# A graph network on one core: every third chunk's sources picked on TensorE, in the scores and in the message-passing edges

**Trace summary.** The page is one execution under the profiler, slowest core; times in us unless marked ns, Lnnn a source line. Parts: engine busy times, 40 slices in busy tenths (PEclk is TensorE's granted clock), DMA queues, the critical chain, the costliest instruction groups (busy, mean ns, idle before and its releaser), DMA issues. The chain is left out here.

```text
span 5909.6 us, 73675 instructions
## 1 busy us (share of the span) xinstructions
PE 4326.9 (73%) x27126; PEld 2051.1 (35%) x27126; DVE 2869.8 (49%) x5516; ACT 1286.1 (22%) x2284; POOL 3067.4 (52%) x3110
## 2 busy tenths in 40 slices
PE   4366625777785787696578696499995969789696
PEld 3123213333233343233244233133333434434343
DVE  7011133445653444664344564588883535345353
ACT  0011100333650233561133463111110000000000
POOL 0777514663232665122666122676625767657674
PEclk9866756898895898896788797699997979889797
DMA  4122212332210333120233221222212424234241
GB/s 120 35 48 45 41 17 37 59 65 44 66 60 13 63 61 61 46 75 16 51 65 59 42 76 39 40 49 48 47 31 66 99 63 99 61 82 97 65 102 38
DMA packets 684759, 338.51 MB, mean 57 GB/s; under 512 B 520522, under 2 KB 608165, under 8 KB 682869
## 3 DMA queue, kind: packets, MB, share of 16 engines
q1 hardware_dynamic: 590612, 284.89, 19.3%
q0 software_dynamic: 93792, 48.96, 6.8%
HBM read 220.46 MB, written 105.43 MB: 55 GB/s over the span
## 5 line engine op out<-in xcount | busy, mean ns | idle before, releaser
L2441 PE MATMUL tag_hop_ps_p<-tag_hop_mask,tag_pick_table 125*128 125x512 bf16 x4368 | 983.8, 381 | 154.3 <-DVE tag_hop_mask L2380 154.3
L1011 POOL DMA_INDIRECT gat_scores_rows<-node_table,src_ids x912 | 866.2, 950 | 419.9 <-issue 272.5
L2357 POOL DMA_INDIRECT tag_hop_rows<-node_table,src_ids x832 | 856.9, 1030 | 359.0 <-issue 259.5
L2441 PEld LDWEIGHTS tag_hop_ps_p<-tag_hop_mask,tag_pick_table 125*128 125x128 bf16 x4368 | 424.7, 98 | 675.3 <-issue 207.2
L1077 PE MATMUL gat_scores_ps_p<-gat_scores_mask,gat_scores_table 125*128 125x512 bf16 x1512 | 456.9, 464 | 237.0 <-DVE gat_scores_mask L1139 237.0
L1629 POOL TENSOR_TENSOR gat_messages_weighted<-gat_messages_wide,gat_messages_y 128x512 f32<-128x512 f32 x156 | 198.2, 1270 | 803.9 <-ACT gat_messages_wide L1586 803.9
L1964 POOL DMA_INDIRECT equi_edges_rows<-node_table,src_ids x416 | 409.4, 984 | 181.7 <-issue 123.3
L588 POOL DMA_INDIRECT mp_edges_rows<-node_table,src_ids x416 | 394.6, 949 | 126.6 <-issue 126.6
L1028 ACT ACTIVATE gat_scores_bent<-gat_scores_ps_u,gat_scores_bsum 128x512 f32<-128x512 f32 x624 | 377.5, 688 | 375.6 <-PE gat_scores_ps_u L1090 375.6
L454 POOL DMA_INDIRECT starts_dram<-h_self_nodes,first_edge x125 | 120.1, 961 | 611.5 <-DVEq L61 574.9
L1533 DVE TENSOR_TENSOR gat_messages_weighted<-gat_messages_ps_a,gat_messages_y 128x512 f32<-128x512 f32 x468 | 310.1, 683 | 253.8 <-PE gat_messages_ps_a L1471 246.5
(11 more groups left out here) (500 smaller groups left out, 6549.3 us busy)
## 6 DMA issues: line engine op xcount, KB each, us to landing
tag_hop_plc<-place_natural SPq DMA_DIRECT2D x52, 512.0 KB
sums_dram<-tag_hop_ob SPq DMA_DIRECT2D x104, 256.0 KB, 2.2
tag_hop_grp<-group_natural SPq DMA_DIRECT2D x52, 500.0 KB
gat_sums<-gat_messages_ob SPq DMA_DIRECT2D x78, 320.0 KB, 2.2
gat_scores_starts<-starts_dram SPq DMA_DIRECT2D x78, 256.0 KB
gat_values<-gat_scores_xs SPq DMA_DIRECT2D x78, 256.0 KB, 4.7
gat_messages_values<-gat_values SPq DMA_DIRECT2D x78, 256.0 KB
gat_scores_rows<-node_table,src_ids POOLq DMA_INDIRECT x912
```

The lines of the kernel that those rows point to most:

```text
L1011: pool.indirect_dma_start(rows[x % DEEP][:, r, :], None, m.table, bass.IndirectOffsetOnAxis(ap=m.src[:, c * T + r:c * T + r + 1], axis=0))\
L2357: pool.indirect_dma_start(rows[i % 2][:, r, :], None, m.table, bass.IndirectOffsetOnAxis(ap=m.src[:, 2 * i * T + r:2 * i * T + r + 1], axi ...
L2441: last = pe.matmul(ps_p[:, q, :], table[:, v, b * 128:(b + 1) * 128], mask[b][:, q, :], start=(b == 0 and v == 0), stop=(b == G1 - 1 and v ...
```

**Timings so far.**

| what | value |
|---|---|
| time, median of 3 runs | 5875.82 us |
| the profiled execution: its time, its span | 5911.37 us, 5909.6 us |
| PE busy | 4326.9 us (73%) |
| GpSimd (POOL) busy | 3067.4 us (52%) |
| VectorE (DVE) busy | 2869.8 us (49%) |
| gathers of the three score passes | 912, first and last start 977.9 and 3283.3 us |
| gathers of the message pass | 416, first and last start 182.6 and 702.7 us |
| granted TensorE clock, 300 to 400 us (message pass) | 0.70 |
| granted TensorE clock, 1178.6 to 1250 us (scores) | 0.93 |

**Reference program.**

```python
def _L0_gnn_ref(x, degrees, edge_features, W1m, b1m, W2m, b2m, W1u, b1u, W2u, b2u, edge_index):
    src, dst = edge_index[0], edge_index[1]
    msg_in = jnp.concatenate([x[dst], x[src], edge_features], axis=-1)
    msgs = mlp2(msg_in, W1m, b1m, W2m, b2m)              # relu(h @ W1 + b1) @ W2 + b2
    agg = jax.ops.segment_sum(msgs, dst, num_segments=x.shape[0])
    return mlp2(jnp.concatenate([x, agg], axis=-1), W1u, b1u, W2u, b2u)

def gatv2_layer(x, Wl, bl, Wr, br, att, bias, src, dst, n):   # three times, H = 8, C = 32
    xl = (x @ Wl + bl).reshape(n, H, C)
    xr = (x @ Wr + br).reshape(n, H, C)
    e = jax.nn.leaky_relu(xl[src] + xr[dst], NEG_SLOPE)
    logits = jnp.einsum('ehc,hc->eh', e, att)
    ...                                                   # softmax over the edges of a target
    out = jax.ops.segment_sum(xl[src] * alpha[:, :, None], dst, num_segments=n)
    return out.mean(axis=1) + bias
```

**Modification.** Both passes pick every third chunk (nine chunks, 36 picks of a quarter chunk) and gather the other seventeen. Two picks fall into every third turn. In the scores the load of the groups is split from that of the places, and groups are issued for the pick after the next instead of the next. The message pass gets the table, the masks (two sets), the picks and the selects, with four picks ahead of the first turn; the links for later picks are loaded on SP after the turn's store and load. Its hidden product and its message product are split into matmuls of 32 rows by 64 columns and 128 by 64. The diff, cut to its core:

```diff
+PERIOD = 3
+
+
+def turn_of_pick(n):
+
+    return PERIOD * (n // Q - 1) + min(n % Q, PERIOD - 1)
@@ -515,14 +523,23 @@
 
 def mp_edges_step(nc, m):
 
+    gathered = [c for c in range(C) if c % PERIOD]
+    PICKS = Q * len(range(0, C, PERIOD))
+    LEAD = Q
+
+    def picks(t):
+        return [n for n in range(LEAD, PICKS) if turn_of_pick(n) == t]
...
+        table = sb("table", [PN, 3, NB * D], BF16)
+        grp = [sb(f"grp{k}", [PN, FW], F16) for k in range(2)]
+        plc = [sb(f"plc{k}", [128, FW], BF16) for k in range(2)]
+        mask = [[sb(f"mask{k}_{b}", [PN, FW], BF16) for b in range(G1)] for k in range(2)]
+        prod = sb("prod", [128, Q, FW])
+        rest = sb("rest", [PN, BN * D])
+        ps_p = [ps(f"p{k}", [128, FW]) for k in range(2)]
...
+            def load_links(n):
+                c, q, k = PERIOD * (n // Q), n % Q, n % 2
+                after(sp, s["mask_made"], (n - 1) * G1)
+                sp.dma_start(grp[k][:, :], m.grp_n[c, q, :].partition_broadcast(PN)).then_inc(s[f"groups_loaded{k}"], 16)
+                after(sp, s["selected"], n - 1)
+                sp.dma_start(plc[k][:, :], m.plc_n[c, q, :].partition_broadcast(128)).then_inc(s[f"places_loaded{k}"], 16)
+
+            for n in range(2):
+                load_links(n)
             load(0)
             sp.wait_ge(s["w_zeroed"], 1)
...
             load(1)
             load(2)
+            for n in range(2, LEAD + 4):
+                load_links(n)
             for c in range(C):
                 sp.wait_ge(s["sums_copied"], c + 1)
                 sp.dma_start(m.sums_chunks[c], ob[c % 2][:, :]).then_inc(s[f"sums_stored{c % 2}"], 16)
                 if c + DEEP < C:
                     load(c + DEEP)
+                for n in picks(c):
+                    if n + 4 < PICKS:
+                        load_links(n + 4)
...
-            for c in range(C):
-                after(pool, s["src_turned"], c - DEEP + 1)
+            for x, c in enumerate(gathered):
+                if x >= DEEP:
+                    pool.wait_ge(s["src_turned"], gathered[x - DEEP] + 1)
                 for r in range(R):
-                    pool.indirect_dma_start(rows[c % DEEP][:, r, :], None, m.table,
+                    pool.indirect_dma_start(rows[x % DEEP][:, r, :], None, m.table,
                                             bass.IndirectOffsetOnAxis(ap=m.src[:, c * T + r:c * T + r + 1], axis=0))\
-                        .then_inc(s[f"src_rows{c % DEEP}"], 16)
+                        .then_inc(s[f"src_rows{x % DEEP}"], 16)
...
         def _(pe):
-            pe.wait_ge(s["w_loaded"], 16 * n_w)
+            def pick(n, groups):
+                for b in groups:
+                    pe.wait_ge(s["mask_made"], n * G1 + b + 1)
+                    if b == 0:
+                        after(pe, s["selected"], n - 1)
+                    for v in range(3):
+                        last = pe.matmul(ps_p[n % 2][:, :], table[:, v, b * 128:(b + 1) * 128], mask[n % 2][b][:, :],
+                                         start=(b == 0 and v == 0), stop=(b == G1 - 1 and v == 2))
+                    if b == G1 - 1:
+                        last.then_inc(s["picked"], 1)
             def take_in(c):
                 k = c % DEEP
-                pe.wait_ge(s[f"src_rows{k}"], 16 * T * (c // DEEP + 1))
-                after(pe, s["src_copied"], c)
-                for g in range(G):
-                    last = pe.transpose(ps_xs[:, g, :], rows[k][:, g * Q:(g + 1) * Q, :].rearrange("p q f -> p (q f)"), m.ident[:, :])
+                if c % PERIOD == 0:
+                    pe.wait_ge(s["selected"], Q * (c // PERIOD + 1))
+                    after(pe, s["src_copied"], c)
+                    for q in range(Q):
+                        last = pe.matmul(ps_xs[32 * q:32 * q + 32, :, :], m.stack[:, :], prod[:, q, :], start=True, stop=True)
+                else:
+                    x = gathered.index(c)
+                    pe.wait_ge(s[f"src_rows{x % DEEP}"], 16 * T * (x // DEEP + 1))
+                    after(pe, s["src_copied"], c)
+                    for g in range(G):
+                        last = pe.transpose(ps_xs[:, g, :], rows[x % DEEP][:, g * Q:(g + 1) * Q, :].rearrange("p q f -> p (q f)"),
+                                            m.ident[:, :])
                 last.then_inc(s["src_turned"], 1)
...
+                for w, x in ((w1s, xs), (w1d, xd)):
+                    for q in range(Q):
+                        p, at, rows_q = q // 2, 64 * (q % 2), slice(32 * q, 32 * q + 32)
+                        pe.matmul(ps_u[at:at + 64, p, :], w[rows_q, p, at:at + 64], x[c % 2][rows_q, :, :],
+                                  start=(w is w1s), stop=False)
                 for p in range(2):
-                    pe.matmul(ps_u[:, p, :], w1s[:, p, :], xs[c % 2][:, :, :], start=True, stop=False)
-                    pe.matmul(ps_u[:, p, :], w1d[:, p, :], xd[c % 2][:, :, :], start=False, stop=False)
-                    last = pe.matmul(ps_u[:, p, :], w1e[:, p, :], ef[k][:, :, :], start=False, stop=True)
+                    last = pe.matmul(ps_u[:, p, :], w1e[32 * p:32 * p + 32, p, :], ef[k][32 * p:32 * p + 32, :, :],
+                                     start=False, stop=True)
                 last.then_inc(s["u_made"], 1)
             def messages(c):
                 pe.wait_ge(s["hidden_ready"], c + 1)
                 after(pe, s["msg_ready"], c)
-                pe.matmul(ps_m[:, :], w2[:, 0, :], hid[c % 2][:, 0, :], start=True, stop=False)
-                pe.matmul(ps_m[:, :], w2[:, 1, :], hid[c % 2][:, 1, :], start=False, stop=True).then_inc(s["msg_made"], 1)
+                for p in range(2):
+                    last = pe.matmul(ps_m[64 * p:64 * p + 64, :], w2[:, p, 64 * p:64 * p + 64], hid[c % 2][:, p, :], start=True, stop=True)
+                last.then_inc(s["msg_made"], 1)
...
+            pe.wait_ge(s["table_made"], 1)
+            for n in range(LEAD):
+                pick(n, range(G1))
+            pe.wait_ge(s["w_loaded"], 16 * n_w)
             for t in range(C + 2):
                 if 0 <= t - 2 < C:
                     messages(t - 2)
+                if picks(t):
+                    pick(picks(t)[0], range(0, 4))
                 if t < C:
                     take_in(t)
                 if 0 <= t - 1 < C:
                     hidden(t - 1)
+                for n in picks(t):
+                    pick(n, range(4 if n == picks(t)[0] else 0, G1))
                 if 0 <= t - 2 < C:
                     sums(t - 2)
 
...
+            def make_masks(i):
+                dve.wait_ge(s[f"groups_loaded{i % 2}"], 16 * (i // 2 + 1))
+                after(dve, s["picked"], i - 1)
+                for b in range(G1):
+                    dve.tensor_scalar(mask[i % 2][b][:, :], grp[i % 2][:, :], m.groups[:, b:b + 1], None, ALU.is_equal)\
+                       .then_inc(s["mask_made"], 1)
+
+            def select(i):
+                q, k = i % Q, i % 2
+                dve.wait_ge(s[f"places_loaded{k}"], 16 * (i // 2 + 1))
+                if i >= Q:
+                    dve.wait_ge(s["src_turned"], PERIOD * (i // Q - 1) + 1)
+                dve.wait_ge(s["picked"], i + 1)
+                dve.scalar_tensor_tensor(prod[:, q, :], plc[k][:, :], m.place[:, 0:1], ps_p[k][:, :],
+                                         ALU.is_equal, ALU.mult).then_inc(s["selected"], 1)
...
+            make_masks(0)
+            for i in range(Q):
+                make_masks(i + 1)
+                select(i)
...
                     after(dve, s["sums_turned"], c - 1)
                     after(dve, s["msg_scanned"], c)
                     scan_groups(dve, m, sc[c % 2], msg[c % 2], sc[1 - c % 2], c).then_inc(s["msg_scanned"], 1)
+                for i in picks(t):
+                    if i + 1 < PICKS:
+                        make_masks(i + 1)
+                    select(i)
...
-PERIOD = 4
...
+
+    def picks(t):
+        return [n for n in range(LEAD, PICKS) if turn_of_pick(n) - 1 == t]
...
-            def load_links(n):
+            def load_groups(n):
+                after(sp, s["mask_made"], (n - 1) * G1)
+                sp.dma_start(grp[n % 2][:, :], m.grp_n[PERIOD * (n // Q), n % Q, :].partition_broadcast(PN))                  .then_inc(s[f"groups_loaded{n % 2}"], 16)
+
+            def load_places(n):
                 c, q, k = PERIOD * (n // Q), n % Q, n % 2
-                after(sp, s["mask_made"], (n - 1) * G1)
-                sp.dma_start(grp[k][:, :], m.grp_n[c, q, :].partition_broadcast(PN)).then_inc(s[f"groups_loaded{k}"], 16)
                 after(sp, s["selected"], n - 1)
                 sp.dma_start(plc[k][:, :], m.plc_n[c, q, :].partition_broadcast(128)).then_inc(s[f"places_loaded{k}"], 16)
 
             for n in range(2):
-                load_links(n)
+                load_groups(n)
+                load_places(n)
...
             for n in range(2, LEAD + 1):
-                load_links(n)
+                load_groups(n)
```

(41 more changed lines are left out.)

**After the run.** Run time went up by 1.2%.

The kernel got slower: 5949.14 us (median of 4 runs, 5941.88 to 5954.33), ratio 1.0117 to the kernel before (5881.69 us, median of the 4 runs compared with it), 95% interval 1.0091 to 1.0143. With the old message pass put back alone the kernel took 5857.18 us. So the message pass lost 92 us, and the scores gained about 18 us against the kernel before in the runs of that experiment (5875.65 us).

A forecast was written before the change was run, and what follows sets the result against it. It took the scores to be held by a chain crossing the load queue and the message pass to be bound by gathers. Scores minus 130 us and message pass plus 70 gave 5815 us, range 5680 to 5930.

The forecast's parts named there:

- the scores term: Scores stages: turns 1.7 us shorter, over 26 turns and three layers, making the kernel 130 us faster.
- The cause of the slowdown: Message pass: group rows queued behind the store of the sums and next loads close one loop of 19 to 23 us.
- that term: Message-passing stage: the new loop against 20 us a chunk, plus picks ahead of the first turn, 70 us slower.
- The loop: Message pass: pick, hidden product, message, scan, sums and load in sequence, 19 to 23 us against 20.
- A third part: Message pass: four picks ahead of the first turn add about 25 us.
- The new turn: Scores: a turn becomes about 16.2 us, 1.7 us less, after loading groups two turns ahead and adding a third more picks.
- The old one: Scores before the change: a turn of 17.9 us, from four turns in 71.44 us.
- 3.5 us a turn for groups loaded ahead: Scores: loading groups two turns ahead takes some 3.5 us a turn away.
- The small tiles: Message pass: smaller matmul tiles shorten the loop by some 3 us, already counted in the stage's 70 us.
- The sentence for the other side: Whole kernel: if the message-pass loop takes 25 us a turn and the scores gain only 60, 5950 us.
- The sentence for a row that arrives early: Message pass: if the group row arrives early enough, the kernel falls to 5650 us.

**Why the prediction was wrong.**

The prediction was 5815 us: scores 130 us faster, message pass 70 us slower. The kernel went to 5949.14, because the message pass lost more and the scores gained a seventh of what was forecast. The step that failed most is the scores term.

- **The cause of the slowdown: the rows for the picks come too late in the message pass.** Named rightly. The gathers bound that stage at 20 us a turn before; picking a third of the chunks took that bound away and put a loop in its place. The group row for the next pick is loaded on the SP queue behind the wait for the turn's sums, the store, the target rows and four feature loads; it lands, becomes masks, and only then can the next turn's pick, and with it the turn, begin. In the trace VectorE waits 9.7 to 12.9 us for it in each of 21 turns, 254.7 us in the stage, and three turns take 75.0 us against 60. With the message pass put back alone the kernel took 5857.18 us, so the pass cost 92 us. With only the loads moved ahead of the wait for the sums, the waits for group rows fell to 23.6 us, three turns took 48.1 us and the kernel 5754.84: 194 us less than the change, and 102 less than with the message pass put back, with every pick still done. The picks cost time only in the loop that the late row closes.
- **The size of that term: 70 us forecast, 92 measured.** The loop was put at 19 to 23 us a turn and is 25.1 on average over 21 turns. Two parts were short. From the start of the copy of the sums to the first mask it is 9.0 to 10.1 us in these turns, not 8. And the turn with two picks is 28.4 us, against 22.9 and 23.7: TensorE does the whole second pick before the sums (1.79 us of waiting for its masks and 4.71 us of matmuls), so the copy of the sums starts 12.4 us after the source copy, against 7.7. A third part was too long: 25 us were added for four picks ahead of the first turn. The first source copy did move from 205.8 to 229.5 us, but the third started at 244.7 against 244.8 before, so that lead cost the stage nothing; the 21 turns cost some 105 us, and shorter turns at the end gave some 15 back. The terms as stated do not give 70 either: with the middle of the loop's range they give 26 + 25 = 51.
- **The scores term failed: 130 us forecast, about 18 measured** (5875.65 to 5857.18 us, with the message pass put back). The new turn was right, 16.2 us forecast and 16.3 on average over 21 turns of the first layer. The old one was wrong in three ways. The 17.9 us were read from one cycle of four turns; 21 turns of the first layer averaged 17.4 us in that trace and 17.2 in a second one. The gain was then multiplied by 26 turns, though the last two turns of that layer took 29.7 us after and 19.6 before. And the one profiled execution of before was 35 us over the median of its timed runs; a second was 20 us shorter, all of it in these stages. The term was also added up too high: a third more of a pick of 21 matmuls, at 4.20 us for twelve, is 2.45 us a turn and not 2, and taken from 3.5 that leaves 1.05 us a turn, not 1.7, or 82 us.
- **The step that should have been seen: the wait was moved, not removed.** The prediction counted 3.5 us a turn for groups loaded ahead. The masks' wait did go, and two turns of three are 11.9 us now. But the place row of a second pick in the same turn is still issued behind a load that waits until the turn's logits have begun, and that turn is 24.7 us, with VectorE idle 10.95 us for the place row. VectorE's waits show the exchange over the three layers: 476.7 us for groups before, 253.2 us for places after. With both loads issued ahead of that one the double turn was 18.4 us, three turns 42.2, and the kernel took 5794.49 us, 155 us less than the change.
- **The small tiles: about 3 us a turn forecast, 2.7 measured.** With whole products put back alone the kernel took 6014.87 us, 66 us more than the change. This part of the change was a gain, in a stage where TensorE idles more than a third of the time. The four 32 by 64 products of the sources run side by side: eight records of 512 columns take 1.09 us together, while one whole product takes 1.02. The Trainium skill, page "TensorE: Matmul & The Clock Gate", section "Part 3: Packing small matmuls — row/col tiling", says that matmuls in different 32-row tiles of the array run concurrently; the trace agrees.
- **The sentence for the other side gave 5950 us, and that it met 5949.14 is luck.** It took 25 us a turn in the message pass and 60 us from the scores. The turn came true. But 26 turns at 5 us more are 130 us, where the message pass lost 92, and the scores gained 18, not 60; the two errors cancel. The sentence for a row that arrives early, 5650 us, takes 96 us from the message pass (5876 - 130 - 5650). That held: with the loads moved ahead it took 102 us from it.

**What to carry to other kernels.**

When a bound is taken off a pipelined stage, walk the next loop before summing: list for each load what the queue that issues it must wait for first, and which wait of that list depends on the turn that needs the load. A small load that is needed early belongs ahead of the queue's waits for late results; here that one move, made in one stage at a time, was worth 194 us in the message pass and 155 us in the scores, without touching the arithmetic. And a stage that hangs on landing times can vary from run to run (two executions of the kernel before differed by 21 us in the scores, 17 of it in waits for group rows), so the gain of a change there is not read from one trace of each kernel.

**What the runs showed of the hardware.**

- The busy share did not tell the granted clock. Before, the message pass ran at a mean of 0.71 with TensorE busy 279 of 420 us and two idle stretches a turn, 3.3 us before the gathered rows and 3.6 before the sums; a whole product there took 1.91 us at the lower level, 1.2 GHz (granted clock 0.50), and 1.02 at 2.4 GHz (1.00). With the change the clock was 0.80 at only 42.6 of 75 us busy, with one idle stretch of some 9 us a turn and one of 1.5. With the group and place loads moved ahead of the wait for the sums it was 0.96 in the message pass; with the same move in the scores it was 1.00 there, where TensorE was busy 191 of 196 us. So taking away a wait gave back more than the wait: twelve pick matmuls took 4.98 us behind an idle stretch of 8.73 us (granted clock 0.54), and 2.76 us without one (1.00). Over three turns TensorE was busy 42.6 us before that move and 38.0 after it, so of the 26.9 us saved some 4.6 are the same work done faster. A whole product at either level, in the kernel before, and the four small ones that replace it, after:

```profile
446.44 1.91 PE L641 MATMUL mp_edges_ps_u<-mp_edges_xs,mp_edges_w1s 128*128 128x512 f32 x2
...
468.18 1.02 PE L642 MATMUL mp_edges_ps_u<-mp_edges_xd,mp_edges_w1d 128*128 128x512 f32 x2
...
500.36 1.09 PE L699 MATMUL mp_edges_ps_u<-mp_edges_xs,mp_edges_w1s 32*64 32x512 f32 x8
```

- A row of 1 KB spread over 125 partitions took 4.2 us from the start of its issue to the first instruction that used it (512.70 to 516.93; 3.4 to 4.9 us over 21 turns), a little less than half of the 9.3 us from the copy of the sums to the first mask. The rest was the copy itself, 0.60 us, and the queue ahead of the row. The Trainium skill, page "DMA: Bandwidth & Descriptors", section "Rules for kernel authors", advises to issue a DMA early and wait for it late, so that its fixed cost overlaps with work; here the two runs with these loads issued earlier agree (5754.84 and 5794.49 us against 5949.14).
